# Attention and FFN block on one core: no fold product, the up projection of two tiles on halves of TensorE's columns, 16 inner units instead of 8 pairs

**Trace summary.** How to read it: one execution, slowest core, us unless ns; L and a number is a source line. 1 busy time by engine, 2 the same in 40 slices (tenths; PEclk the granted TensorE clock), 3 DMA queues, 4 the chain that set the end, 5 groups by cost and what they waited for, 6 DMA issues and landing times.

```text
span 3614.3 us, 114899 instructions
## 1 busy us (share of the span) xinstructions
PE 3568.6 (99%) x44191; PEld 2313.2 (64%) x44191; DVE 2383.0 (66%) x7844; ACT 2362.4 (65%) x6846; POOL 1581.4 (44%) x4168
## 2 busy tenths in 40 slices
PE   8999999999999999999999999999999999999997
PEld 6666666666666666666666666666666666666664
DVE  4676666666666666666766766766766766666664
ACT  2667667666666666666666666666666676676664
POOL 3444444444444444444434444444444444444443
PEclk9999999999999999999999999999999999999998
DMA  4212122122222122122122122222122121221121
GB/s 170 66 58 74 58 70 74 58 64 72 66 65 72 56 66 80 56 66 70 50 82 70 51 73 65 65 73 65 58 79 66 57 74 58 70 74 59 64 72 33
DMA packets 222067, 245.59 MB, mean 68 GB/s; under 512 B 50945, under 2 KB 149249, under 8 KB 221522
## 3 DMA queue, kind: packets, MB, share of 16 engines
q1 hardware_dynamic: 221522, 238.22, 21.0%
HBM read 168.20 MB, written 35.82 MB: 56 GB/s over the span
## 4 chain that ended last, share of the span: by engine, by line
PE 94%; DVE 2%; issue 2%; POOL 1%; ACT 1%; SPq 0%; DMA 0%; POOLq 0%; DVEq 0%; ACTq 0%
PE d_bank L985 25%; PE pt_bank L1074 13%; PE d_bank L993 12%; PE d_bank L989 11%; PE s_bank L1017 10%; PE pv_bank L1099 10%; PE d_bank L996 3%; PE pv_bank L1102 3%; PE d_bank L1003 3%; PE d_bank L978 2%; PE d_bank L1000 1%; PE pt_bank L1081 1%; PE s_bank L953 1%; DVE s_bank L796 0%; DVE tmp L839 0%
## 5 line engine op out<-in xcount | busy, mean ns | idle before, releaser
L667 ACT ACTIVATE pts<-pt_bank 128x512 f32<-128x512 f32 (+1 forms) x1024 | 596.0, 582 | 1043.6 <-PE pt_bank L1074 1036.4
L985 PE MATMUL d_bank<-ht,wqkv 128*128 128x256 f32 x4160 | 1096.5, 385 | 1.3 <-ACT ht L577 1.3
L530 POOL TENSOR_SCALAR_AFFINE_SELECT pts<-pts 128x256 f32<-128x256 f32 x896 | 390.1, 435 | 1575.6 <-ACT pts L667 1575.6
L599 ACT ACTIVATE probs<-probs,negm 128x272 f32<-128x272 f32 (+1 forms) x2052 | 1038.4, 508 | 45.4 <-DVE negm L814 45.4
L985 PEld LDWEIGHTS d_bank<-ht,wqkv 128*128 128x128 f32 x4160 | 721.2, 191 | 240.3 <-issue 182.0
L796 DVE COPY_PREDICATED s_bank<-beyond,s_bank 128x512 f32<-128x512 int8 x448 | 310.9, 694 | 577.8 <-PE s_bank L1017 575.9
L814 DVE CUSTOM_DVE_ANT_0 probs<-s_bank,mask_none 128x272 f32<-128x272 f32 x1664 | 633.8, 437 | 14.3
L1074 PE MATMUL pt_bank<-ident,probs 128*128 128x128 f32 x3968 | 618.5, 277 | 10.0 <-ACT tails L625 10.0
L1074 PEld LDWEIGHTS pt_bank<-ident,probs 128*128 128x128 f32 x3968 | 468.3, 141 | 244.5 <-issue 181.8
L532 POOL TENSOR_SCALAR_AFFINE_SELECT pts<-pts 128x256 f32<-128x256 f32 x1024 | 453.5, 443 | 231.0 <-ACT pts L667 231.0
L993 PE MATMUL d_bank<-wo,ot 128*128 128x512 f32 x1040 | 518.1, 601 | 1.2 <-DVE tmp L839 1.2
(11 more groups left out here) (105 smaller groups left out, 3679.1 us busy)
## 6 DMA issues: line engine op xcount, KB each, us to landing
xin<-in_x SPq DMA_DIRECT2D x66, 512.0 KB, 5.1
x<-in_x SPq DMA_DIRECT2D x66, 512.0 KB, 4.0
out<-x SPq DMA_DIRECT2D x66, 512.0 KB, 2.9
xt<-in_x_t SPq DMA_DIRECT2D x64, 512.0 KB, 3.6
kw<-kw SPq DMA_DIRECT2D x64, 512.0 KB, 4.1
rts<-scr_r SPq DMA_DIRECT2D x1024, 32.0 KB, 1.9
scr_r<-rinvt SPq DMA_DIRECT2D x1024, 1.0 KB
spread<-scr_s SPq DMA_DIRECT2D x64, 256.0 KB, 3.2
```

The costliest lines, as they stand in the source:

```text
L530: pool.affine_select(out=pair[:, :, FAR, :], in_=pair[:, :, DIAG, :], compare_op=ALU.is_ge, fill=0.0, base=-1, pattern=[[0, 2], [-1, P]], ...
L599: act.activation(probs[:, h, lo:KEPT], probs[:, h, lo:KEPT], ACT.Exp, scale=-1.0, bias=negm[:, tile, h:h + 1], accum_out=sums[:, tile, h:h ...
L667: act.activation(pts[:, h:h + 2, lo:3, :], pt_bank[:, :].rearrange("p (a b n) -> p a b n", a=2, b=2)[:, :, lo - 1:2, :], ACT.Copy).then_in ...
L985: return pe.matmul(bk[:, gi * CH:(gi + 1) * CH], wqkv[:, k, col:col + P], ht[:, par, k, :], start=k == 0, stop=k == KD - 1)
```

**Starting point.**

| | kernel before |
|---|---|
| median of three executions | 3613.21 us |
| the profiled execution | 3616.04 us |
| its span in the profile | 3614.3 us |
| granted TensorE clock, mean | 0.993 of full speed |
| TensorE matmuls (PE) | 3568.6 us busy, 99%, 44191 instructions |
| VectorE (DVE) | 2383.0 us, 66%, 7844 |
| ScalarE (ACT) | 2362.4 us, 66% |
| GpSimd (POOL) | 1581.4 us, 44% |
| chain of waits | PE 94%, DVE 2%, issue 2%, POOL 1%, ACT 1% |

**Computes.**

```python
h = _layernorm(x) * (1 + ca) + sa
x = x + ga * attn(h)            # 16 heads of 32, causal window of 256 keys and 16 prefix keys, w_qkv, w_out
h = _layernorm(x) * (1 + cb) + sb
s = jnp.einsum('btd,dm->btm', h, Win) + bin_        # 512 -> 64
u = jax.nn.relu(s[..., None] * W1 + b1)             # 64 x 16, elementwise
g = jnp.einsum('btmh,mh->btm', u, W2) + b2          # 16 -> 1 for each channel
x = x + gb * (jnp.einsum('btm,md->btd', g, Wout) + bout)   # 64 -> 512
```

**Modification.** The up projection now puts tile 0 on the array's columns 0 to 63 and tile 1 on columns 64 to 127: two products of 64 columns by 128 rows for each of the four k. `st`, `relu` and `acc` become 128 x 128 with a tile on each half of the partitions. All 16 units are gone through on each half, over the slots 3 to 16 of ScalarE and 5 to 18 of VectorE, with 8 `relu` buffers instead of 4. The product with `fold` and its eviction are gone; the down projection reads `acc` itself with a `wout2` that is zero in the other tile's rows. `b2` goes into the first accumulation. `bout` times the gate is added to the residual by GpSimd (`BIAS`, one 128 x 1024 addition a step, and `GB` once for each batch element). The order of the dense products is changed, and the second transposition (`T2b`) stands one atom later.

```diff
-DENSE = [("OP0", 2, 86), ("UP", 4, 43), ("OP0", 2, 86), ("QK0", 8, 43), ("QK1", 8, 43), ("OP1", 2, 86), ("G", 1, 53),
-         ("OP1", 2, 86), ("V1", 2, 86), ("DN0", 1, 86), ("V1", 2, 86), ("QK2", 2, 43), ("DN1", 1, 86), ("QK2", 6, 43),
-         ("V2", 4, 86), ("QK3", 2, 43), ("T2a", 1, 44),
-         ("QK3", 3, 43), ("T2b", 1, 44), ("QK3", 3, 43)]
+DENSE = [("OP0", 2, 86), ("UP", 4, 25), ("OP0", 2, 86), ("QK0", 8, 43), ("QK1", 8, 43), ("OP1", 4, 86), ("V1", 4, 86), ("QK2", 5, 43), ("DN0", 1, 86), ("QK2", 3, 43),
+         ("V2", 1, 86), ("DN1", 1, 86), ("V2", 3, 86), ("QK3", 2, 43), ("T2a", 1, 44),
+         ("QK3", 4, 43), ("T2b", 1, 44), ("QK3", 2, 43)]
...
-RELU_AT = [3, 3, 4, 5, 5, 6, 7, 8]
-ACC_AT = [4, 4, 5, 6, 6, 8, 8, 9]
+RELU_AT = [3, 3, 4, 5, 6, 7, 9, 11, 11, 12, 12, 13, 14, 15, 15, 16]
+ACC_AT = [5, 5, 6, 6, 8, 9, 10, 13, 13, 13, 14, 14, 17, 17, 18, 18]
...
-                     (9, "LN1"), (12, "Y"), *((z, f"Z{j}") for j, z in enumerate((18, 18, 24, 24))),
+                     (9, "LN1"), (12, "Y"), *((z, f"Z{j}") for j, z in enumerate((18, 21, 24, 24))),
...
-POOL_SLOTS = at_slots(*((8 * q + 6, f"K{q}") for q in range(QUADS)), *((END[x] + 1, x) for x in SUMS),
+POOL_SLOTS = at_slots((8, "GB"), (11, "BIAS"), *((8 * q + 6, f"K{q}") for q in range(QUADS)), *((END[x] + 1, x) for x in SUMS),
...
-        st = sb("st", [P, CH])
-        relu = sb("relu", [P, 4, CH])
-        acc = sb("acc", [P, CH])
-        gt = sb("gt", [M + 1, CH])
+        st = sb("st", [P, P])
+        relu = sb("relu", [P, 8, P])
+        acc = sb("acc", [P, P])
...
+            def bias(s):
+                par = s.f_col() % 2 if s.p < NC // 2 else NB % 2
+                wait_apart(pool, (gbb_done, s.b + (1 if s.first else 2)), (xn_ready, s.n(2, 4)),
+                           (add_done, s.n(4, CREDIT_ADD)), (res_loaded[s.k], s.base(16) + 16))
+                pool.tensor_tensor(x2[:, s.k, :, :], x2[:, s.k, :, :], gbb[:, bass.ds(par, 1), :].to_broadcast([P, 2, D]),
+                                   ALU.add).then_inc(biased, 1)
...
-                    elif j >= 4:
-                        act.wait_ge(acc_done, s.n(NJ, j - 3))
-                    act.activation(relu[:, j % 4, :], st[:, :], ACT.Relu, bias=b1c[:, j:j + 1],
+                    elif j >= 8:
+                        act.wait_ge(acc_done, s.n(NJ, j - 7))
+                    act.activation(relu[:, j % 8, :], st[:, :], ACT.Relu, bias=b1c[:, j:j + 1],
                                    scale=w1c[:, j:j + 1]).then_inc(relu_ready, 1)
...
-                    ins = dve.tensor_scalar(acc[:, :], relu[:, 0, :], w2c[:, 0:1], None, ALU.mult)
+                    ins = dve.tensor_scalar(acc[:, :], relu[:, 0, :], w2c[:, 0:1], b2c, ALU.mult, ALU.add)
...
             def ffn_up(bk, k):
-                return pe.matmul(bk[:, 0:CH], win2[:, k, :], h2t[:, k, :], start=k == 0, stop=k == KD - 1)
-
-            def ffn_hidden(s, bk):
-                pe.wait_ge(acc_done, s.n(NJ, NJ))
-                return pe.matmul(bk[0:M, 0:CH], fold[:, :], acc[:, :], start=True, stop=True)
+                for t in range(2):
+                    rows = slice(t * M, (t + 1) * M)
+                    ins = pe.matmul(bk[rows, 0:P], win2[:, k, rows], h2t[:, k, t * P:(t + 1) * P],
+                                    start=k == 0, stop=k == KD - 1, skip_group_check=True)
+                return ins
 
             def ffn_down(bk, t):
-                return pe.matmul(bk[:, :], gt[0:M + 1, t * P:(t + 1) * P], wout65[:, :], start=True, stop=True)
+                return pe.matmul(bk[:, :], acc[:, :], wout2[:, t, :], start=True, stop=True)
...
                     elif name == "DN0":
-                        pe.wait_ge(*s.taken("G"))
+                        pe.wait_ge(acc_done, s.n(NJ, NJ))
```

More of the change, by code:

```diff
@@ L24 @@
 GROUPS, QUADS, PAIRS = SLOTS // 4, SLOTS // 8, SLOTS // 2
-DENSE = [("OP0", 2, 86), ("UP", 4, 43), ("OP0", 2, 86), ("QK0", 8, 43), ("QK1", 8, 43), ("OP1", 2, 86), ("G", 1, 53),
[3 rows of a table removed]
-BANKS = (("OP0", "QK1", "G", "V1", "DN1", "V2", "T2a", "T2b"), ("UP", "QK0", "OP1", "DN0", "QK2", "QK3"))
+DENSE = [("OP0", 2, 86), ("UP", 4, 25), ("OP0", 2, 86), ("QK0", 8, 43), ("QK1", 8, 43), ("OP1", 4, 86), ("V1", 4, 86), ("QK2", 5, 43), ("DN0", 1, 86), ("QK2", 3, 43),
+         ("V2", 1, 86), ("DN1", 1, 86), ("V2", 3, 86), ("QK3", 2, 43), ("T2a", 1, 44),
+         ("QK3", 4, 43), ("T2b", 1, 44), ("QK3", 2, 43)]
+BANKS = (("OP0", "QK1", "V1", "DN0", "V2", "T2a", "T2b"), ("UP", "QK0", "OP1", "QK2", "DN1", "QK3"))
 ORDER = [name for items in BANKS for name in items]
@@ L83 @@
 ACT_SLOTS = at_slots(*((END[x], x) for x in ORDER if x[0] in "TQV"),
-                     *((RELU_AT[j], f"U{j}") for j in range(8)), *((25 + 2 * h, f"M{h}") for h in range(2)))
+                     *((RELU_AT[j], f"U{j}") for j in range(16)), *((25 + 2 * h, f"M{h}") for h in range(2)))
 DVE_SLOTS = at_slots(*((8 * q + 6, f"I{q}") for q in range(QUADS)), *((8 * q + 4, f"N{q}") for q in range(QUADS)),
-                     *((ACC_AT[j], f"A{j}") for j in range(8)),
-                     *((aside(END[x]), x) for x in ("OP0", "G", "DN0", "OP1", "DN1", "UP")),
-                     (9, "LN1"), (12, "Y"), *((z, f"Z{j}") for j, z in enumerate((18, 18, 24, 24))),
+                     *((ACC_AT[j], f"A{j}") for j in range(16)),
+                     *((aside(END[x]), x) for x in ("OP0", "DN0", "OP1", "DN1", "UP")),
+                     (9, "LN1"), (12, "Y"), *((z, f"Z{j}") for j, z in enumerate((18, 21, 24, 24))),
                      (aside(END["OP1"] + 2), "LN2"), (aside(END["OP1"] + 5), "X2"))
-POOL_SLOTS = at_slots(*((8 * q + 6, f"K{q}") for q in range(QUADS)), *((END[x] + 1, x) for x in SUMS),
+POOL_SLOTS = at_slots((8, "GB"), (11, "BIAS"), *((8 * q + 6, f"K{q}") for q in range(QUADS)), *((END[x] + 1, x) for x in SUMS),
                       (10, "LN1"), (END["OP1"] + 3, "LN2"))
@@ L115, in attention_block @@
     M = win.shape[1]
-    NJ = w1.shape[1] // 2
-    assert 2 * M == P and WINDOW == CH and CB == 8 and DH == 32 and NJ == 8
+    NJ = w1.shape[1]
+    assert 2 * M == P and WINDOW == CH and CB == 8 and DH == 32 and NJ == 16
     x_rows = x.rearrange("b s d -> (b s) d")
@@ L131, in attention_block @@
         win2 = sb("win2", [P, KD, P])
-        fold = sb("fold", [P, M])
-        wout65 = sb("wout65", [M + 1, D])
+        wout2 = sb("wout2", [P, 2, D])
+        boutb = sb("boutb", [P, D])
+        gbb = sb("gbb", [P, 2, D])
         small = sb("small", [P, 3 * NJ + 2])
         w1c, b1c, w2c = small[:, 0:NJ], small[:, NJ:2 * NJ], small[:, 2 * NJ:3 * NJ]
-        binc, b2c = small[:, 3 * NJ:3 * NJ + 1], small[0:M, 3 * NJ + 1:3 * NJ + 2]
+        binc, b2c = small[:, 3 * NJ:3 * NJ + 1], small[:, 3 * NJ + 1:3 * NJ + 2]
         modt = sb("modt", [P, 4, KD, NB + 2])
@@ L225, in attention_block @@
         add_done, relu_ready, acc_done = sem("add_done"), sem("relu_ready"), sem("acc_done")
+        gbb_done, biased = sem("gbb_done"), sem("biased")
         stored = [sem(f"stored{i}") for i in range(2)]
@@ L308, in attention_block @@
         gate_rows = [tmp[0:NB, i, :] for i in range(2)]
-        SETUP_SILU, SETUP_MOD, SETUP_GATES, SETUP_DVE = 4, 6, 16, 23
+        SETUP_SILU, SETUP_MOD, SETUP_GATES, SETUP_DVE = 5, 7, 17, 22
         SETUP_PE = 6
-        W_LOADS = 14
+        W_LOADS = 16
         CONST = 20
         ZEROED = CONST + 2
-        EPI = ["UP", "OP0", "G", "OP1", "DN0", "DN1", "T2a", "T2b", "UP_", "G_", "DN0_", "DN1_"]
+        EPI = ["UP", "OP0", "OP1", "DN0", "DN1", "T2a", "T2b", "UP_", "DN0_", "DN1_"]
         def epi_item(name):
@@ L344, in _ @@
                 rows = slice(i * M, (i + 1) * M)
-                cols = slice(i * NJ, (i + 1) * NJ)
                 sp.dma_start(win2[:, :, rows], win.rearrange("(k p) n -> p k n", p=P)).then_inc(w_loaded, 16)
-                sp.dma_start(w1c[rows, :], w1[:, cols]).then_inc(w_loaded, 16)
-                sp.dma_start(b1c[rows, :], b1[:, cols]).then_inc(w_loaded, 16)
-                sp.dma_start(w2c[rows, :], w2[:, cols]).then_inc(w_loaded, 16)
+                sp.dma_start(w1c[rows, :], w1).then_inc(w_loaded, 16)
+                sp.dma_start(b1c[rows, :], b1).then_inc(w_loaded, 16)
+                sp.dma_start(w2c[rows, :], w2).then_inc(w_loaded, 16)
                 sp.dma_start(binc[rows, :], bin_.rearrange("(m a) -> m a", a=1)).then_inc(w_loaded, 16)
-            sp.dma_start(b2c, b2.rearrange("(m a) -> m a", a=1)).then_inc(w_loaded, 16)
-            sp.dma_start(wout65[0:M, :], wout).then_inc(w_loaded, 16)
-            sp.dma_start(wout65[M:M + 1, :], bout.rearrange("(a n) -> a n", a=1)).then_inc(w_loaded, 16)
+                sp.dma_start(b2c[rows, :], b2.rearrange("(m a) -> m a", a=1)).then_inc(w_loaded, 16)
+                sp.dma_start(wout2[rows, i, :], wout).then_inc(w_loaded, 16)
+            sp.dma_start(boutb[:, :], bout.rearrange("(o n) -> o n", o=1).to_broadcast([P, D])).then_inc(w_loaded, 16)
             sp.wait_ge(setup_dve, SETUP_GATES)
```

(63 more changed lines are left out.)

**Forecast.** TensorE, busy 99% of the span, was taken to bound the kernel: 3613 - 91 (fold 37, halves 54) + 2 (final stretch) + 3 (new waits), about 3526 us, range 3508 to 3564.

**Outcome.** Run time went down by 1.6%.

The changed kernel takes 3557.34 us (median of four executions) against 3613.2 us: 56 us or 1.6% less, a ratio of 0.9843 (95% interval 0.983 to 0.9856). The forecast of the direction and the range held; the saving is 56 us and not 87.

What follows compares the result with a forecast made beforehand.

Steps and rivals of the forecast that it cites:

- the direction and the range: Whole kernel: faster with a chance of 0.94, the same 0.02, slower 0.04; range 3508 to 3564 us.
- TensorE sets the time: All 64 steps: TensorE, busy 99% of the span, bounds the kernel; 91 us of its time come off 3613.
- the final stretch: After the steps: two longer chains of units cost some 5 us, the missing fold gives about 3 back.
- new waits: In the steps: 3 us more allowed, since the work moves to engines with room.
- the halves: Up projection: if two 64-column products overlap, each k costs 0.22 instead of 0.43 us, 54 us off in all.
- The fold: Fold product in each step's chain of waits: 0.58 us leaves TensorE, 37 us in 64 steps.
- The units on the other engines: Relus and accumulations at half width: 0.4 us estimated; ScalarE and VectorE gain some 2 us a step, none nears 55.

**Why the direction and the range were right and the saving too large.**

**TensorE sets the time.** The reasoning was that TensorE time taken out of each of the 64 steps comes off the end. It held: the time between the first and the last transposition of the probabilities fell by 51.9 us and the final stretch by 5.5 us, which make up the measured 56 us within 2. The forecast was 91 us less in the steps, 3 us more for new waits and 2 us more in the final stretch; these add up to 3527 us, 1 us above the 3526 that was written. It missed on the halves, which are 54 of the 91 us, on the waits and on the final stretch. The times below are distances from the start of a record on TensorE to the start of the next one.

**The fold.** The 37 us of the product with `fold` were read from the chain of waits (0.58 us a step). Between starts the fold had 36.9 us, and all of it went. It also had edges: it is a product on 64 of the 128 columns, and the record ahead of such a stretch is 93 ns longer (523 instead of 429 ns), the one behind it 56 ns (165 instead of 109), 9.5 us in 64 steps. The forecast left them out.

**The halves.** The forecast was 0.22 us instead of 0.43 for each of the four products of an up projection, 54 us in 64 steps. Inside the stretch that is exact: the records of the two halves start 7 ns apart and the next pair 102 ns later, and there are two pairs for each of the four. But the first pair takes 51 ns more, the last record has 203 ns until the next product starts, 101 more than inside, and the 93 and 56 ns of edges that the fold had paid are now paid here: 0.30 us a step, 19 us. With the up projection alone put back to whole products, the changed kernel took 3595.18 us instead of 3557.34. Of these 38 us the steps have 35.5, to be held against the 54, and the final stretch 3. The Trainium skill, TensorEngine Tiling (Array Packing), Key Properties, says that a change of the tiling mode, not just of the tile, drains TensorE, and that different tiles can load weights and multiply in parallel. The trace agrees with both: 93 ns ahead of the stretch and 101 ns more than inside at its end, and two halves that take the time of one. Fold and halves together gave about 82 us in the steps, where the forecast had 91.

**New waits: the step that failed.** The forecast allowed 3 us for new waits, on the ground that ScalarE, VectorE and GpSimd had room. They had room, and the waits were 34.3 us all the same. The main cause of the shortfall of 31 us is the new dealing of the products over the slots. The transpositions of the probabilities and of the packed prefix columns share one bank of PSUM, and ScalarE must evict the former before the latter may start. The kernel before had 4 to 6 records of products between them; the changed kernel has two in three of a step's four quarters, 0.86 us, and the eviction with its handoffs (the semaphores between the engines) needs longer: the second transposition starts 144 ns after the eviction's end, in the median of every place. With a single product moved ahead of the second transposition in those three quarters, and every engine's other work untouched, the kernel took 3535.8 us, 21.5 less: 27.7 us of the waits went, and about 4 us came back ahead of another transposition into the same bank, which now has too little between it and its forerunner. With one product moved the other way in two quarters of the kernel before, which has none of the added relus, it took 3629.9 us, 17 more. ScalarE's added relus count only in the remaining quarter, where six records stand between and ScalarE reaches the eviction 0.44 us later than before; moving one relu on top of the products moved ahead removed that wait of about 0.1 us a step and won nothing (3537.47 us against 3535.8), since a stall once in each batch element grew by as much. The rest of the sum in the steps is 3.6 us that the changed kernel wins: before, the first record of the down projection, behind a packed transposition, took 485 ns and now 429; the cause of that is not shown.

**The units on the other engines.** A relu of 128 was taken as 0.4 us, and lasts 484 ns by its record; back to back in the final stretch 16 of them take 6.26 us, 0.39 us each. ScalarE's busy time grew by 139 us (65 to 70% of the span), VectorE's by 164 us (66 to 72%) and GpSimd's by 188 us (44 to 50%) over the whole kernel, 2 to 3 us a step each. Only the 0.1 us in one quarter of a step reached the steady step; 27.7 of the 34.3 us of new waits went with the distance alone.

**The final stretch.** The forecast was 2 us more; it was 5.5 us less. The longer chains of units were counted. Not counted was that the stretch has two up projections as well: with these whole again it took 51.4 us instead of 48.3, so that 3 of the 5.5 us are the halves. Nor was it counted that TensorE takes its products in order: the fold had held 8 of 16 records of the last output projection behind it until the accumulation ended, and without it all 16 run beside that chain. In the timelines this stretch from the start of the output projection to the statistics of the next normalization is 12.1 us instead of 15.7, the longer chain of units included, and the second chain at the end costs 0.8 us more; no run tests this part alone.

**Why the page didn't show it.** TensorE's busy share is 99% before and after, and its idle time ahead of the transpositions of the probabilities, while their bank is evicted, is 8.4 us, and was 10.0 before. The waits of 76 to 140 ns lie under the record ahead, whose end is modelled: a record of a 512-row product lasts some 0.6 us where the next one can start 0.43 us later. The Trainium skill, Perfetto Trace Analysis, Identifying the Most-Contended Engine, says that the matmul busy share is no good measure of how close a kernel is to the roofline, since matmuls are pipelined and look smaller in the trace. The trace agrees that the share tells little: it didn't move while 34.3 us of waits came in. The waits show in the starts, and in the weight load of the packed transposition, which stands 31 ns ahead of its matmul where it stood 214 to 428 ns ahead.

**What to carry to other kernels.**

When products are dealt out anew, list for each shared bank what now stands between its two writers, and compare that time with eviction plus handoff (here 0.91 to 0.96 us from the start of the first writer's last record to the eviction's end where ScalarE comes to it at once, 1.34 us where a relu stood ahead, and 0.14 us more); a gain of 82 us on TensorE lost 34 us at four such places in a step, in three of them for the distance alone. Go through all pairs of writers again when one has been moved. Price a narrow product with its edges, and count those it inherits from the one taken out. Where one engine is busy for 99%, compare starts, and look whether weight loads are still early.

That look finds one more such place, in both kernels. The two transpositions of the normalized rows (`T2a`, `T2b`) share a bank, and the second stands too close behind the eviction of the first. In the changed kernel:

```profile
1838.53 1.01 ACT L602 ACTIVATE h2t<-d_bank,modt 128x256 f32<-128x256 f32 x2
...
1839.59 0.42 PEld L994 LDWEIGHTS d_bank<-ident,xn 128*128 128x128 f32 x4 [0.40 <-ACT h2t L602]
1839.59 0.66 PE L994 MATMUL d_bank<-ident,xn 128*128 128x128 f32 x4
```

In 57 of the 64 steps the second one starts some 54 ns after the eviction's end, the record ahead of it has 375 ns instead of 216 (370 in the kernel before), and its own first record 165 instead of 109 ns. That is 12 us in each of the kernels, and no run here moves it.

**What was not expected of the hardware.**

A single transposition between two products costs 109 ns from start to start when its weights were loaded 214 to 428 ns ahead, and 137 ns when it had to wait and they were loaded 31 ns ahead, so such a wait is paid for twice, ahead of the matmul and behind it. The edge of a stretch of products on a part of TensorE's array is the same 93 ns ahead of the 32 x 32 scores, of the 128 x 64 fold and of the 128 x 64 halves; it sits on whichever product comes ahead: the last record of the second transposition of xn had 109 ns before and has 202 ns now that the scores follow it. Halving the width of a relu from 256 to 128 took its record only from 593 to 484 ns in the mean.
